# Second attention's opening: four slots written out, one pair prepared per slot, gathers by known places, last tiles stored one by one

**Profiler page.** The page is one execution under the profiler, slowest core; times in us unless marked ns, Lnnn a source line. Parts: engine busy times, 40 slices in busy tenths (PEclk is TensorE's granted clock), DMA queues, the critical chain, the costliest instruction groups (busy, mean ns, idle before and its releaser), DMA issues.

```text
span 1143.1 us, 25044 instructions
## 1 busy us (share of the span) xinstructions
PE 1008.9 (88%) x7952; PEld 771.9 (68%) x7952; DVE 620.2 (54%) x1395; ACT 517.9 (45%) x1076; POOL 576.8 (50%) x723
## 2 busy tenths in 40 slices
PE   6999999999999995499999973599999997995993
PEld 5677777777777764499999971366666665465862
DVE  4556676667666673122222223589999974831223
ACT  2555555555555551144444421256666664421530
POOL 0222334342525334455555535578888752575656
PEclk9999999999999995699999985599999997997997
DMA  9611222121212222111111111400000000012424
GB/s 339 225 45 45 67 74 62 53 60 46 62 44 62 74 77 67 54 48 48 46 48 46 48 29 28 155 22 28 28 28 28 24 11 10 5 51 69 137 69 117
DMA packets 97744, 73.61 MB, mean 64 GB/s; under 512 B 8288, under 2 KB 92512, under 8 KB 97312
## 3 DMA queue, kind: packets, MB, share of 16 engines
q1 hardware_dynamic: 91552, 60.39, 17.2%
q0 software_dynamic: 6144, 12.60, 3.8%
HBM read 30.49 MB, written 38.27 MB: 60 GB/s over the span
## 4 chain that ended last, share of the span: by engine, by line
PE 71%; POOL 8%; DVE 7%; issue 5%; ACT 4%; DMA 3%; DVEq 1%; SPq 1%; POOLq 0%; ACTq 0%
PE ps L1587 14%; PE ps L1600 7%; PE ps L1672 6%; PE ps L1391 6%; PE ps L1408 5%; PE ps L1419 5%; PE ps L1428 4%; PE ps L1454 4%; PE ps L1678 3%; PE ps L1396 3%; POOL xrows L455 3%; POOL ew L592 3%; PE ps L1660 2%; ACT pT L728 2%; PE ps L1657 2%
## 5 line engine op out<-in xcount | busy, mean ns | idle before, releaser
L409 POOL TENSOR_TENSOR sc<-sc,rinv 128x616 f32<-128x616 f32 x64 | 76.4, 1213 | 223.3 <-DVE rinv L952 223.3
L1197 DVE TENSOR_TENSOR kbd<-ps,qT 128x512 f32<-128x512 f32 (+1 forms) x96 | 60.0, 625 | 214.6 <-PE ps L1587 207.3
L1587 PE MATMUL ps<-qT,rows_all 128*128 128x128 f32 x1344 | 172.5, 281 | 2.3 <-ACT qT L687 1.7
L1587 PEld LDWEIGHTS ps<-qT,rows_all 128*128 128x128 f32 x1344 | 161.7, 196 | 7.8 <-ACT qT L687 6.7
L467 POOL COPY rows_all<-ew 128x1024 f32 (+1 forms) x120 | 92.8, 785 | 113.9 <-PE ps L1587 104.5
L627 ACT COPY pT<-ps 77x512 f32<-77x512 f32 x128 | 71.4, 582 | 116.8 <-PE ps L1419 116.7
L1600 PE MATMUL ps<-rows_all,kbd 128*128 128x128 f32 x672 | 91.3, 276 | 0.1
L728 ACT COPY pT<-ps 77x512 f32<-77x512 f32 x128 | 71.0, 578 | 43.9 <-PE ps L1672 43.1
L1672 PE MATMUL ps<-ident,sc 128*77 128x128 f32 x512 | 81.2, 294 | 10.5 <-POOL sc L519 10.0
L1428 PEld LDWEIGHTS ps<-pT,vv 77*64 77x64 f32 x1024 | 55.2, 139 | 47.5 <-issue 25.5
L519 POOL TENSOR_TENSOR sc<-sc,rinv 128x616 f32<-128x616 f32 x64 | 76.7, 1218 | 16.6 <-DVE rinv L1260 16.4
(11 more groups left out here) (210 smaller groups left out, 1957.1 us busy)
## 6 DMA issues: line engine op xcount, KB each, us to landing
yrows<-zeros SPq DMA_DIRECT2D x16, 1088.0 KB, 5.6
ew<-in_ew SPq DMA_DIRECT2D x1, 6144.0 KB, 18.2
sc<-xrows SPq DMA_DIRECT2D x72, 64.0 KB, 1.8
yrows<-sc SPq DMA_DIRECT2D x72, 64.0 KB, 1.5
rows_all<-xf SPq DMA_DIRECT2D x32, 128.0 KB
xrows<-zeros SPq DMA_DIRECT2D x1, 3072.0 KB, 15.6
ew<-in_ew SPq DMA_DIRECT2D x1, 3072.0 KB, 10.3
sc<-xrows SPq DMA_DIRECT2D x12, 256.0 KB, 2.9
```

Of the source, the lines that this page charges most:

```text
L409: nc.gpsimd.tensor_tensor(p, p, rinv[:, s, k * HALF_HEADS:(k + 1) * HALF_HEADS].unsqueeze(2) .broadcast_to([P, HALF_HEADS, SK]), ALU.mult) ...
L1587: mm = nc.tensor.matmul(ps[:, bank, o:o + P], step_in[:, s, at:at + P], xgT[:, s, k * P:(k + 1) * P], start=True, stop=True)
```

**Old kernel.**

| | kernel before |
|---|---|
| median of 3 runs (range) | 1138.09 us (1135.54 to 1146.15) |
| profiled execution, its own time | 1144.93 us |
| span of its profile | 1143.1 us |
| busy: PE, DVE, POOL, ACT | 1008.9, 620.2, 576.8, 517.9 us |
| PE busy, 672 to 695 us | 6.45 of 23 us, granted clock 0.67 |
| PE busy, 695 to 715 us | 10.09 of 20 us, granted clock 0.50 |
| PE busy, 715 to 735 us | 7.50 of 20 us, granted clock 0.50 |
| PE busy, 735 to 755 us | 19.29 of 20 us, granted clock 0.76 |
| PE busy, 755 to 775 us | 18.97 of 20 us, granted clock 1.00 |

**Task.**

```python
x = x + _L0_xattn_ref(_layernorm(x), ctx, ctx, ...)           # 16 heads of 64
x = x + _L0_ffn_ref(_layernorm(x), gate_w, gate_up_w, down_w) # top 2 of 8 experts
x = x + _L1_xattn_ref(_layernorm(x), ctx, ctx, mask, ...)     # 16 heads of 8
x = x + _L1_ffn_ref(_layernorm(x), router_w, ...)             # top 1 of 16, and a shared one

# second attention
q = split_heads(Q @ Wq.T + bq); k = split_heads(K @ Wk.T + bk); v = split_heads(V @ Wv.T + bv)
scores = einsum('bhqd,bhkd->bhqk', q, k) / sqrt(8)
attn = softmax(where(mask == 0, -inf, scores))
out = einsum('bhqk,bhkd->bhqd', attn, v) @ Wo.T + bo
```

**Change tried.** The last half of the first experts' last eight tiles is stored tile by tile, each when it is done. The gathers of the written-out part read their places directly from `L0.place`; only the loop copies them into `pair_place`, and now earlier in the slot. In the first four slots VectorE combines, measures and normalises one pair a slot (pair b + 1 in slot b), and GpSimd issues four gathers a slot around the root of that pair. The masked keys of the first two batches are made ahead of the first gathers. In slot 0 TensorE takes keys, values and the next scores ahead of turning pair 1, ScalarE the exponential ahead of moving pair 1's turned rows. A one-column exponential stands ahead of ScalarE's first move.

```diff
--- before.py
+++ after.py
@@ -44,6 +44,7 @@
 RL = 400
 V1 = 256
 LAG = 3
+KNOWN = 2 * LAG + 7
 ROOM = 33 * 128
 FILL = (8 * ROOM + 8 * 128) // 128 // 16
 RANKS = 64
@@ -351,8 +352,14 @@
                         if not last:
                             sp.wait_ge(L.tx_ready, L.steps // 2 * (g + 1))
                             load(g + 2, h)
-                        sp.wait_ge(L.y_done, L.steps // 2 * (g + 1))
-                        store(g, h)
+                        if last and h == 1 and L.loads > 1:
+                            for k in range(HALF):
+                                at = rows_at(g, k)
+                                sp.wait_ge(L.y_done, L.tiles - HALF + k + 1)
+                                sp.dma_start(yrows[bass.ds(at, P), :], ysb[:, h * HALF + k, :]).then_inc(L.rows_stored[h], 16)
+                        else:
+                            sp.wait_ge(L.y_done, L.steps // 2 * (g + 1))
+                            store(g, h)
 
                 if L.slots == 2:
                     sp.wait_ge(L.tails_ready, 1)
@@ -519,39 +526,49 @@
                     nc.gpsimd.tensor_tensor(p, p, rinv[:, s, :].rearrange("p (j r) -> p j r", j=4)[:, :, 2 * k:2 * k + 2].unsqueeze(3)
                                             .broadcast_to([P, 4, 2, SK]), ALU.mult).then_inc(c["p"], 1)
 
-            def fetch_results(i, s):
-
-                if not (isinstance(i, int) and i == 0):
+            def fetch_rows(i, s, place):
+                for k in range(2):
+                    nc.gpsimd.indirect_dma_start(yin[:, s, k, :], None, yrows, bass.IndirectOffsetOnAxis(place[k], 0)
+                                                 ).then_inc(yin_loaded[s], 16)
+
+            def fetch_known(i, s):
+
+                if i:
                     pool.wait_ge(comb_done, 2 * i + s - 1)
-                copied = 2 * i + s + 1 if isinstance(i, int) else pool.to_reg(2 * i + s + 1)
+                fetch_rows(i, s, [L0.place[:, k * NB + 2 * i + s:k * NB + 2 * i + s + 1] for k in range(2)])
+
+            def copy_place(i, s):
+
+                pool.wait_ge(comb_done, 2 * i + s - 1)
                 nc.gpsimd.tensor_copy(pair_place[:, s, :].unsqueeze(1),
                                       L0.place[:, :].rearrange("p (k b) -> p b k", k=2)[:, bass.ds(2 * i + s, 1), :]
                                       ).then_inc(pair_place_ready, 1)
 
+            def fetch_results(i, s):
+
+                copied = pool.to_reg(2 * i + s + 1 - KNOWN)
                 pool.wait_ge(L0.rows_stored[0], 16 * L0.loads * L0.tiles // TURN)
                 pool.wait_ge(pair_place_ready, copied)
-                for k in range(2):
-                    nc.gpsimd.indirect_dma_start(yin[:, s, k, :], None, yrows,
-                                                 bass.IndirectOffsetOnAxis(pair_place[:, s, k:k + 1], 0)).then_inc(yin_loaded[s], 16)
+                fetch_rows(i, s, [pair_place[:, s, k:k + 1] for k in range(2)])
 
             nc.gpsimd.memset(v1m[:, :, :, :], 0.0).then_inc(v1z, 1)
             copy_contexts1(0)
-            for h in range(2):
-                pool.wait_ge(L0.rows_stored[h], 16 * L0.loads * L0.tiles // TURN)
-            fetch_results(0, 0)
-            fetch_results(0, 1)
             pool.wait_ge(ld_small, 16 * SMALL_LOADS)
             mask_keys(0, 0, 0)
             mask_keys(1, 0, 1)
+            for h in range(2):
+                pool.wait_ge(L0.rows_stored[h], 16 * L0.loads * L0.tiles // TURN)
+            fetch_known(0, 0)
+            fetch_known(0, 1)
+            fetch_known(1, 0)
             root_inputs(0)
-            fetch_results(1, 0)
-            fetch_results(1, 1)
-            root_inputs(1)
-            fetch_results(2, 0)
-            fetch_results(2, 1)
+            fetch_known(1, 1)
 
             def slot1(i, s):
                 b = 2 * i + s
+                static = isinstance(i, int)
+                if not static:
+                    copy_place(*((i + 3, 1) if s == 0 else (i + 4, 0)))
                 if past(b, 1):
                     normalise1(b - 1, 1 - s)
                 if between(i, 0, PAIRS - 2):
@@ -559,16 +576,30 @@
                     if s == 1:
                         pool.wait_ge(c["v"], b + 1)
                         copy_contexts1(i + 1)
-                if isinstance(b, int) and b == 0:
-                    fetch_results(3, 0)
+                if not static:
+                    fetch_results(*((i + 3, 1) if s == 0 else (i + 4, 0)))
+                elif b == 0:
+                    fetch_known(2, 0)
+                    root_inputs(1)
+                    fetch_known(2, 1)
+                elif b == 1:
+                    fetch_known(3, 0)
                     root_inputs(2)
-                if s == 0 and between(i, 0, PAIRS - 4):
-                    fetch_results(i + 3, 1)
-                if s == 1 and between(i, 0, PAIRS - 5):
-                    fetch_results(i + 4, 0)
+                    fetch_known(3, 1)
+                elif b == 2:
+                    fetch_known(4, 0)
+                    root_inputs(3)
+                    fetch_known(4, 1)
+                elif b == 3:
+                    fetch_known(5, 0)
+                    root_inputs(4)
+                elif s == 0 and between(i, 2, PAIRS - 4):
+                    fetch_known(i + 3, 1)
+                elif s == 1 and between(i, 2, PAIRS - 5):
+                    fetch_known(i + 4, 0)
                 if s == 0 and past(i, 2):
                     root_results(i - 2)
-                if s == 1 and between(i, 0, PAIRS - 4):
+                if s == 1 and between(i, 2, PAIRS - 4):
                     root_inputs(i + 3)
 
             in_slots(pool, slot1)
@@ -773,6 +804,12 @@
 
             def slot1(i, s):
                 b = 2 * i + s
+                if isinstance(b, int) and b == 0:
+                    move_k1(1)
+                    move_v1(0, 0)
+                    exponentials1(0, 0)
+                    move_xT1(1, results=False)
+                    return
                 if past(b, 2):
                     move_oT1(b - 2)
                 if s == 0:
@@ -798,6 +835,7 @@
                 if past(b, 1):
                     move_pT1(b - 1, 3)
 
+            nc.scalar.activation(ssum[:, 0, 0:1], minus_half[:, 0:1], ACT.Exp)
             move_k1(0)
             move_xT1(0, results=False)
             move_q1(0)
@@ -1280,17 +1318,17 @@
             def slot1(i, s):
                 b = 2 * i + s
                 subtract_max1(b, s)
-                if isinstance(b, int) and b == 0:
-                    combine(1)
-                    input_statistics(1)
-                    norm_inputs(1).then_inc(c["xh"], 1)
-                    sums1(0, 0)
-                    combine(2)
-                    input_statistics(2)
+                if isinstance(b, int) and b < 4:
+                    combine(b + 1)
+                    if b > 1:
+                        residual1(b - 2)
+                    input_statistics(b + 1)
+                    sums1(b, s)
+                    if b < 3:
+                        norm_inputs(b + 1).then_inc(c["xh"], 1)
+                    return
                 if s == 0 and between(i, 0, PAIRS - 3):
-                    normed = norm_inputs(i + 2)
-                    if isinstance(i, int) and i < 2:
-                        normed.then_inc(c["xh"], 1)
+                    norm_inputs(i + 2)
                 if s == 1 and past(i, 2):
                     norm_results(i - 2).then_inc(c["xh"], 1)
                 if between(i, 0, PAIRS - 4):
@@ -1304,8 +1342,7 @@
                     result_statistics(i - 2)
                 if s == 1 and between(i, 0, PAIRS - 4):
                     input_statistics(i + 3)
-                if past(b, 1):
-                    sums1(b, s)
+                sums1(b, s)
 
             dve.wait_ge(ld_small, 16 * SMALL_LOADS)
             nc.vector.tensor_scalar(mask_add[:, :], mask_in[:, :], 0.0, -3e38, ALU.is_equal, ALU.mult).then_inc(mask_step, 1)
@@ -1705,6 +1742,15 @@
 
             def slot1(i, s):
                 b = 2 * i + s
+                if isinstance(b, int) and b == 0:
+                    keys1(1)
+                    values1(0, 0)
+                    scores1(1, 1)
+                    turn_rows1(1, results=False)
+                    pe.wait_ge(c["xt_moved"], 2)
+                    pe.wait_ge(c["k_moved"], 2)
+                    pe.wait_ge(c["v_moved"], 1)
+                    return
                 if s == 0:
                     if between(i, 0, PAIRS - 2) or past(i, LAG):
                         turn_rows1(i + 1, inputs=between(i, 0, PAIRS - 2), results=past(i, LAG))
```

**Estimate beforehand.** It took a chain of waits, with no engine full, to bound the opening: 3 us gained at the start and 14.5 in four slots, together 17.5, less 0.5 for the load, gave 1121 us, 1113 to 1130 in 8 of 10 cases.

**Outcome.** The kernel now needs 1.4% less time.

The kernel takes 1128.05 us (median of 4 runs, 1126.26 to 1129.91); the runs of the kernel before taken with it have a median of 1140.3 us. The ratio is 0.9864, with a 95% interval of 0.9837 to 0.9891: 1.4% faster. The two medians by themselves lie 12.25 us apart, 1.1%; the runs of the kernel before are spread over 10.6 us. The forecast was 1121 us with a range of 1113 to 1130.

The account below looks back on a forecast made before the run.

Parts of the forecast that it names:

- the first exponential and the next scores, behind pair 1's rows: Old slot 0 of second attention: both wait behind pair 1's rows; putting them ahead helps take slot 0's chain off the path.
- The start: Up to the first row maximum: first gather some 4 us earlier, about 1 us given back, 3 us gained at 700.47.
- Four slots of 9.5 us: Slots 0 to 3: GpSimd's gathers and normalisation make 6.4 us, with gaps 9.5; four are 38 us, 14.5 less than 52.5.
- the load of the next weights: Starts when three pairs are combined; pair 3's gathers fall into it, partly hidden behind the subtraction; 0.5 us taken off.
- A plain shift to the end: After slot 4 both versions have the same pairs prepared, so the gain stays to the end and the loop keeps its pace.
- The rival, three gathers in turn at 8.12 us each: Opening: three gathers each wait the full 8.12 us on the path, 24 us against 17.5 gained; kernel takes 1145 us.

**Why the prediction was nearly right, and which step failed.**

Times in the opening are read between row maxima: the maximum is VectorE's first step on a slot's scores, a slot is one batch, and a pair is two. The time fell to 0.9864 of the kernel before (0.9837 to 0.9891), mainly because the first slot of the second attention no longer prepares pair 2, nor waits for pair 3, before it goes on: the stretch from the first row maximum to the second fell from 25.93 to 7.54 us. The next three slots took 5.65 us of that back, as they now hold that work. With slot 0's scores, exponential and sums put back behind pair 1's rows, and still one pair a slot, the first stretch is 11.57 us, so 4.03 of the 18.39 us belong to the order and 14.36 to the rest, preparing one pair a slot above all. The forecast also had the first exponential and the next scores, behind pair 1's rows, as a cause of the old slot's length; neither is on the old chain of waits, and those scores were done at 712.15 us, 14 us before VectorE took them. The new slots by themselves, with the old stores and copied places, bring 10.10 us from the last expert tile to the fifth row maximum; the stores one by one and the known places by themselves bring 7.15 on the old order; together they bring 15.41.

- **The start, forecast 3 us earlier: 2.67 measured.** The forecast had the first gather some 4 us earlier and 1 us given back. With the stores one by one and the known places alone the gather starts 4.15 us earlier and the first maximum comes 4.81 earlier. With the whole change the gather starts only 3.07 earlier, because the masked keys now stand ahead of it and end 0.16 us before it, at 681.64 us. What is given back at the first maximum is 2.14 us, not 1: 1.08 by that later start, which the forecast had not priced, and 1.06 by the rest, close to the 1 us that it gave for two more gathers ahead of the first root.
- **Four slots of 9.5 us, 38 in all, paced by GpSimd's four gathers and its normalisation: 39.79 measured, and another pace.** They are not alike: 7.54, 9.50, 13.66, 9.09. In the chain of waits over these slots GpSimd's gathers have 22.3%, and 20.9% is one landing of 8.32 us under the load of the next weights; the normalisation of 2.40 us stands there once, with 1.24. With that load moved away the slots are 7.54, 9.52, 9.22 and 8.80, 35.08 in all. VectorE is then busy for 33.23 of the 35.08 us and GpSimd for 27.45, and no normalisation is on the chain: it goes through VectorE's steps, two gathers and a root. So without the load the pace is a round between the two engines, mostly VectorE's. That 9.5 us came near is luck.
- **The failed step: the load of the next weights "stands against it", with 0.5 us taken off.** With that load moved behind most of the second attention the new opening is 4.62 us shorter, so its price there is nine times the forecast's. And it was no new burden: with the load moved away from the kernel before, its opening is 8.93 us shorter, 5.44 of it in slot 0. The 8.12 us landing that the prediction read as a threat to the new order already stood on the old chain, as VectorE's wait of 5.80 us at the end of slot 0. Another 3.69 us is in slot 2, where TensorE's clock came back earlier. So the load gave the change 4.3 us (8.93 less 4.62) instead of costing it 0.5; without the load in either, the change gains 11.1 us (66.68 less 55.58) up to the fifth maximum. The sum came close all the same, with 2.67 for 3 us at the start and 12.74 for 14.5 us less 0.5 in the slots, because two misses nearly cancel: the slots without the load are 2.9 us shorter than its 38, and the load costs them 4.7 us instead of 0.5.
- **A plain shift to the end: so measured.** From the fifth row maximum to the 32nd both kernels take 195.88 us.
- **The rival, three gathers in turn at 8.12 us each: one measured.** Pair 3's four gathers met the load, and they overlapped each other: the last of them stood on the chain with 8.32 us. The gathers of pair 4 wait until pair 3 is combined, at 725.50 us, when the load is nearly over.
- **The clock, which the sum left out.** In the kernel before, TensorE ran at 0.50, that is 1.2 of 2.4 GHz, from 680 to 740 us. Dummy products that raised it to 0.78 (695 to 715 us) and 0.83 (715 to 735) shortened slots 1 and 2 by 5.8 us together and left slot 0 at 26.66. The clock is no part of the gain in slot 0. The 3.69 us that slot 2 gained there are the same that it gains when the load is moved away, since either brings the clock back before it. How much of slots 1 and 2 after the change rests on the earlier return of the clock was not measured by itself.

The time lies 7 us above the forecast of 1121, inside the range. By the ratio most of it is the base, which moves from run to run: 0.9864 of the 1138.09 us that the forecast started from is 1122.6, and the 15.41 us of the opening lie 1.6 below the 17 forecast. By the medians, 1128.05 against 1140.3, the base is 2.2 us of it and a smaller gain the rest. The runs do not settle which.

Before, ScalarE loaded its table for 1.28 us in slot 0, directly ahead of the exponential; after, the load stands at 678.21 us, where ScalarE waits for the keys anyway. What this move is worth was not tried by itself: the load was not on the old chain, but with the stores one by one and the known places alone it was, at 702.06 us. The Trainium skill, page "ScalarE: Activation LUTs", section "What ACT_TABLE_LOAD costs", gives about 1283 ns for such a load whatever the set; this trace has the same 1283 ns. The gather issued at 716.26 landed at 724.58, ahead of the last piece of the load, which was issued at 713.16 and took 13.2 us. The Trainium skill, page "DMA: Bandwidth & Descriptors", section "SWDGE vs HWDGE vs iDMA", says that GpSimd's and SyncE's transfers feed different queues inside each DMA engine, which goes round-robin between them; the trace agrees in so far as the gather did not wait for the end of the load, but it took 8.32 us where the median landing of such gathers is 2.6.

**What to carry to other kernels.**

An opening that builds a lead of several stages in its first slot pays for the whole lead before any work flows; build one stage a slot, with the work that needs nothing new ahead of it. Before a wait is booked as a risk of the new order, look whether it stands on the old chain already: a landing that is slow under a large load costs the old version too, and taking the load away from both versions tells what the change itself is worth. Two improvements of one opening are not a sum: measured alone they made 7.15 and 10.10 us, together 15.41. One reason shows at the start: the masked keys, moved ahead of the first gather, hid behind the wait for the stores, and once the stores came early they delayed that gather by 1.08 us.

**What the runs showed of the hardware.**

TensorE's clock moved between its two levels inside the opening. These stretches of 5 us of the trace after have these columns: PE, PEld, DVE, ACT and POOL busy, each with its count, PE clock, DMA share, GB/s. The mean clock is 0.50 (1.2 of 2.4 GHz) from 705 to 710 us, 0.83 to 0.85 from 710 to 730, 0.50 again from 730 to 735, after a stretch in which TensorE was busy for 2.06 of 5 us, and 0.96 behind that, with 4.69 busy. In the kernel before it was still at 0.50 from 730 to 740 us, with TensorE busy for 5.00 and 4.92 of 5 us, and at 1.00 from 745.

```profile
705.00:710.00 5.00, 3.04 (x10) 2.06 (x11) 4.68 (x6) 1.90 (x4) 4.49 (x5) 0.50 0.16 39
710.00:715.00 5.00, 4.91 (x50) 3.00 (x48) 4.43 (x12) 2.45 (x5) 4.08 (x7) 0.85 0.50 152
715.00:720.00 5.00, 3.50 (x25) 2.86 (x26) 3.24 (x4) 2.81 (x7) 4.68 (x5) 0.83 0.99 417
720.00:725.00 5.00, 4.69 (x51) 2.51 (x53) 0.74 (x3) 2.08 (x4) 0.29 (x1) 0.83 0.68 268
725.00:730.00 5.00, 2.06 (x16) 1.29 (x16) 4.72 (x13) 0.89 (x3) 3.73 (x4) 0.85 0.12 32
730.00:735.00 5.00, 2.60 (x12) 2.18 (x12) 4.87 (x7) 2.39 (x3) 4.50 (x6) 0.50 0.10 26
735.00:740.00 5.00, 4.69 (x57) 2.61 (x56) 4.58 (x10) 1.80 (x4) 4.62 (x5) 0.96 0.13 31
```

An addition on VectorE took longer while GpSimd multiplied. The first two additions of a pair take 0.60 us together in slot 0, with GpSimd at no work that the profile counts. In slot 1, beside GpSimd's normalisation from 707.86 to 710.27 and its masked keys behind it, the same two take 2.46 us, and in slot 3 2.45. In slot 2 the rows come late, after the normalisation, and each addition takes 0.35 us. With the load moved away they take 2.33 us in slot 2 as well. So each such meeting goes with some 1.8 us more on the chain; no run moved GpSimd's work away to try it by itself.

```profile
701.17 0.60 DVE L1250 SCALAR_TENSOR_TENSOR x_res<-oT,topw,x_res 128x128 f32<-128x128 f32 x2
...
708.69 2.46 DVE L1250 SCALAR_TENSOR_TENSOR x_res<-oT,topw,x_res 128x128 f32<-128x128 f32 x2
```

Copying a place on GpSimd costs more than the copy. Before, a copy of about 0.19 us was followed by 0.77 to 0.85 us without work ahead of the gather, with two waits between them (for the stored rows and for the copy); with the new slots alone, the old stores and copied places, there was one wait between them, and it was 0.27 us, 0.58 at the first. Without a copy, two gathers follow each other with 0.30 us between them. That the second wait is the difference was not tried by itself.
